# Edge slots in seven groups of 512 destinations instead of five of 640

## What was changed

Groups become 512 destinations, so there are seven (the last has 53 nodes), 175 buckets and 61 steps. A tile of a round takes four large matmuls and four one-hots a step. The first stage and the layers have one-hots of 128 x 512 and one matmul a subtile, and seven PSUM banks of sums in place of five and a remainder. Keys no longer fit in the sort's positive range and are coded with the sign bit; the histogram's bucket one-hot has 175 columns.

```diff
-DST_BLOCKS = 5
-DST_GROUPS = HI // DST_BLOCKS
+DST_BLOCKS = 4
+DST_GROUPS = -(-HI // DST_BLOCKS)
 DST_NODES = DST_BLOCKS * P
 BUCKETS = DST_GROUPS * HI
 FILLS = BUCKETS + 3 * DST_GROUPS
-TILE, QUADS, STEPS1 = BANK, 4, 58
+TILE, QUADS, STEPS1 = BANK, 4, 61
...
-FILLER = BUCKETS * P + KEY_BIAS
-TABLE_BLOCKS = HI
+
+FILLER = BUCKETS * P
+KEY_ZERO = 88 * P
+TABLE_BLOCKS = DST_GROUPS * DST_BLOCKS
...
+        def key_bits(link, to, key, below):
+
+            V = nc.vector
+            link(V.tensor_scalar(below, key, float(KEY_ZERO), -1.0, ALU.is_lt, ALU.mult))
+            link(V.tensor_scalar(to, key, -float(KEY_ZERO), None, ALU.add))
+            link(V.tensor_tensor(to, to, below, ALU.bitwise_xor))
+            link(V.tensor_scalar(to, to, float(KEY_BIAS), None, ALU.add))
+            link(V.tensor_scalar(to, to, ID_BITS, None, ALU.logical_shift_left))
+            link(V.tensor_scalar(below, below, 31, None, ALU.logical_shift_left))
+            link(V.tensor_tensor(to, to, below, ALU.bitwise_or))
...
-            ramp = sb("ramp", [P, P], F32, own)
-            ramp16 = sb("ramp16", [P, P], BF16, own)
+            ramp = sb("ramp", [P, BUCKETS], F32, own)
+            ramp16 = sb("ramp16", [P, BUCKETS], BF16, own)
...
-                    def key_of(to, of):
-
-                        link(V.tensor_scalar(of, of, ID_BITS, None, ALU.logical_shift_right))
-                        link(V.tensor_scalar(to, of, -float(KEY_BIAS), float(BUCKETS * P - 1), ALU.add, ALU.min))
+                    def key_of(of):
+
+                        below = key_below[0:of.shape[0], 0:of.shape[1]]
+                        link(V.tensor_scalar(below, of, 0.0, -1.0, ALU.is_lt, ALU.mult))
+                        link(V.tensor_scalar(of, of, 1, ID_BITS + 1, ALU.logical_shift_left, ALU.logical_shift_right))
+                        link(V.tensor_scalar(of, of, -float(KEY_BIAS), None, ALU.add))
+                        link(V.tensor_tensor(of, of, below, ALU.bitwise_xor))
+                        link(V.tensor_scalar(of, of, float(KEY_ZERO), float(BUCKETS * P - 1), ALU.add, ALU.min))
...
# first stage (and the layers, with message in place of found)
-                                    nc.tensor.matmul(to[0], found[c % 2][:, i, :], dst_hot[n % HOTS1][:, 0:BANK], start=False, stop=False)
-                                    nc.tensor.matmul(to[1], found[c % 2][:, i, :], dst_hot[n % HOTS1][:, BANK:DST_NODES], start=False, stop=False).then_inc(added, 1)
+                                    nc.tensor.matmul(to, found[c % 2][:, i, :], dst_hot[n % HOTS1][:, :], start=False, stop=False).then_inc(added, 1)
...
# rounds
-                        FINDS = (range(0, 4), range(4, 6), range(6, 7), range(7, 9))
+                        FINDS = (range(0, 4), range(4, 6), range(6, 8))
...
-                                dve.wait_ge(tile_done, (k - 1) * QUADS)
+                                dve.wait_ge(tile_done, (k - 1) * QUADS if k < STEPS1 else TILES)
...
-                            for b in range(3 if k < STEPS1 else 0):
+                            for b in range(2 if k < STEPS1 else 0):
                                 hot_block(k, b)
                             rise_by_weight(k - 2)
                             if k < STEPS1:
-                                hot_block(k, 3)
+                                hot_block(k, 2)
                             scan_best(k - 2)
                             if k < STEPS1:
-                                hot_block(k, 4)
+                                hot_block(k, 3)
                             turn_best(k - 2)
```

## The program it belongs to

```python
def _L1_gnn_ref(signal, weights, edge_src, edge_dst, itr):      # itr = 10
    def step(f, _):
        up = jnp.maximum(f[edge_dst] - f[edge_src], 0.0) * jnp.sqrt(weights)[:, None]
        inf_norm = jnp.maximum(jax.ops.segment_max(up, edge_src, num_segments=n), 0.0)
        return (f + inf_norm, None)
...
x = layernorm(x + segment_sum(x[src], dst))          # _L0
x = layernorm(x + _L1(x, edge_weight, src, dst, 10))
x = layernorm(x + _L2(x, ...))                       # 3 layers, each a weighted segment_sum by dst
x = layernorm(x + _L3(x, ...))                       # MLP of each edge, mean by dst
```

## Baseline

| | before |
|---|---|
| median of 3 runs | 10016.51 us (10013.99 to 10047.27) |
| profiled execution, its time | 10024.13 us |
| its span | 10022.4 us |
| TensorE / VectorE / ScalarE / GpSimd busy | 63% / 67% / 39% / 31% |
| ten rounds, from the end of the first to that of the last (line 1518) | 3006.7 to 7007.9 us, 444.6 us a round |

### Profiler output for the unedited kernel

How to read it: one execution, slowest core, us unless ns; L and a number is a source line. 1 busy time by engine, 2 the same in 40 slices (tenths; PEclk the granted TensorE clock), 3 DMA queues, 4 the chain that set the end, 5 groups by cost and what they waited for, 6 DMA issues and landing times. The chain is left out here.

```text
span 10022.4 us, 140860 instructions
## 1 busy us (share of the span) xinstructions
PE 6274.0 (63%) x41452; PEld 3101.0 (31%) x41922; DVE 6736.1 (67%) x11394; ACT 3917.2 (39%) x5017; POOL 3060.0 (31%) x2943
## 2 busy tenths in 40 slices
PE   3100210039788787879778797878677778455555
PEld 2100210025333343434334343433343434222222
DVE  8864820039687788778778787878787989633333
ACT  0000000012455455545445555545675767223223
POOL 0047057740132232323232232323000000455553
PEclk9999965569899899989889898989999999777777
DMA  2000000024666666667666676766221212101110
GB/s 80 3 13 1 4 18 9 9 60 152 189 214 211 199 223 209 217 199 230 194 201 220 200 231 202 225 199 213 67 62 54 66 52 66 22 18 25 22 21 23
DMA packets 493714, 1158.29 MB, mean 116 GB/s; under 512 B 115153, under 2 KB 150649, under 8 KB 492678
## 3 DMA queue, kind: packets, MB, share of 16 engines
q1 hardware_dynamic: 241952, 815.85, 25.5%
q10 hardware_dynamic: 157440, 298.89, 8.4%
q0 software_dynamic: 93568, 33.84, 2.8%
HBM read 932.28 MB, written 216.20 MB: 115 GB/s over the span
## 5 line engine op out<-in xcount | busy, mean ns | idle before, releaser
L1396 PE MATMUL acc<-dst_hot,parts 128*128 128x512 bf16 x11130 | 2920.2, 388 | 699.1 <-issue 464.2
L1455 ACT ACTIVATE parts_out<-acc 96x1024 bf16<-96x1024 f32 x2320 | 2338.7, 1019 | 2110.2 <-PE acc L1407 1798.8
L1360 POOL DMA_INDIRECT group_best<-best_dram,best_row x1250 | 1338.3, 1071 | 3123.0 <-SPq L1326 2772.3
L1271 DVE TENSOR_SCALAR dst_hot<-dst_rows,node_f 128x2048 bf16<-128x2048 int16 x2910 | 2051.1, 740 | 260.3 <-PE acc L1407 209.5
L1396 PEld LDWEIGHTS acc<-dst_hot,parts 128*128 x11600 | 1057.9, 99 | 1941.1 <-issue 833.0
L905 POOL DMA_INDIRECT gathered<-table_dram,source_index x719 | 729.5, 1015 | 2142.2 <-POOLq L152 1631.5
L300 POOL DMA_INDIRECT got<-edges_dram,record_index x928 | 962.0, 1037 | 840.2 <-DVEq L768 548.8
L1678 PE MATMUL sums_by_dst<-dst_hots,edge_message 128*96 128x512 bf16 x2436 | 880.4, 399 | 282.7 <-DVE dst_hots L1767 279.3
L1407 PE MATMUL acc<-source,parts 128*128 128x128 bf16 x9280 | 926.0, 223 | 12.6 <-issue 7.9
L1215 DVE TENSOR_SCALAR dst_hots_first<-node_row,dst_col 128x640 bf16<-128x640 int16 x928 | 321.9, 387 | 817.9 <-remote 545.1
L1407 PEld LDWEIGHTS acc<-source,parts 128*128 x9280 | 641.9, 99 | 651.4 <-issue 386.7
(11 more groups left out here) (373 smaller groups left out, 7783.7 us busy)
## 6 DMA issues: line engine op xcount, KB each, us to landing
dst_rows<-step_dst_dram SPq DMA_DIRECT2D x582, 512.0 KB, 4.9
source<-source_dram SPq DMA_DIRECT2D x582, 512.0 KB, 10.5
best_dram<-best_out ACTq DMA_DIRECT2D x580, 256.0 KB
factor<-step_weight_dram ACTq DMA_DIRECT2D x560, 256.0 KB
sources<-source_dram SPq DMA_DIRECT2D x174, 512.0 KB, 3.6
src_rows<-step_src_dram SPq DMA_DIRECT2D x58, 512.0 KB
source_dram<-source_made SPq DMA_DIRECT2D x58, 512.0 KB
group_best<-best_dram,best_row POOLq DMA_INDIRECT x1250
```

The lines of the kernel that those rows point to most:

```text
L1271: nc.vector.tensor_scalar(hot[k % 2][b][:, :], index_rows[k % 3][:, :], node_f[:, b:b + 1], None, ALU.is_equal).then_inc(hot_ready, 1)
L1360: pool.indirect_dma_start(group_best[:, g, h, :], None, best_dram, bass.IndirectOffsetOnAxis(ap=best_row[:, i:i + 1], axis=0)).then_inc(en ...
L1396: nc.tensor.matmul(acc[n % 3][:, 0:TILE], blocks[b], hot[k % 2][b][:, q * TILE:(q + 1) * TILE], start=(b == 0), stop=(b == DST_BLOCKS - 1))
L1455: act.activation(moved[n % (2 * QUADS)][:, :], acc[n % 3][0:SPLIT, :], ACT.Copy).then_inc(tile_moved, 1)
```

## A guess before measuring

It took rounds as bound by nearly full TensorE and VectorE, with DMA at 0.78. Setup +120, rounds -110 and the rest -20 gave about -10 us: 10005 us, range 9880 to 10120.

## Timing with the edit

Run time went up by 7.2%.

The changed kernel takes 10760.66 us (median of 10 runs) against 10021.78 us. The ratio is 1.0717, 95% interval 1.0689 to 1.0745; it leaves out one of the ten runs, which fell in a slower state of the chip (11978.31 us). The profiled executions have spans of 10760.1 us and 10022.4 us.

What follows compares the result with a forecast made beforehand.

Steps and rivals of the forecast that it cites:

- 120 us for setup: Setup: 64 us for record gathers, 44 us for the histogram's bucket one-hot and some 12 us for key coding.
- 11 us off each of ten rounds: Rounds: each falls from 444.6 us to 433 us, 110 us less in all.
- 20 us off the rest: First aggregation and the three layers: together they give back some 20 us through a smaller one-hot.
- 345 us of steps: Each round: 61 steps at 5.65 us take 345 us, against 58 steps and 360 us before.
- 42 us of stalls: Each round: stretches where all engines run less take 42 us, against some 40 us before.
- 46 us at the turn from one round to the next: Turn of each round: 46 us against some 44 us before, for two more maxima of 0.99 us.
- the strongest way to the other side: Rounds: stalls grow with 175 gathers or transfers hold steps at 5.9 us; no gain, 10120 us; slower given 0.28.
- 5.65 us from 6.2 us a step: Steps of the rounds: engine time leaves some 5.2 us, DMA share rises to about 0.86; 5.65 us was taken.
- the stretch of the record gathers: Tail of setup, where GpSimd alone works: 48 more record gathers at 1.33 us each add 64 us.
- the wider one-hot of the buckets: Setup's histogram, VectorE full: 3500 elements in place of 2500 cost 1.1 us more, 40 times, 44 us.
- key coding: Setup: coding the keys adds some 12 us.
- 5% more subtiles: First aggregation and layers: these eat most of the gain from the other one-hot (0.327 us) shrinking by a fifth.

## Afterwards

### Why the prediction was wrong

The prediction added 120 us for setup, took 11 us off each of ten rounds and 20 us off the rest, and came to no change; the kernel became 740 us slower. Setup came out near its price; the rounds failed. A round was to be 345 us of steps, 42 us of stalls and 46 us at the turn from one round to the next, 433 us; it became 365 us of steps (at the 5.98 us a step that they take without gathers), 90 us of stalls and 56 us at the turn, 511 us. The stalls are the term that missed most.

1. **The main cause: the gathers of a round are not free.** During a round GpSimd issues an indirect DMA, a gather, for each bucket, 175 in place of 125. The prediction let the round's stalls grow from 40 to 42 us; that they might grow with the gathers was named as the strongest way to the other side, but priced as a round that gains nothing. In fact the kernel before with only 50 gathers a round added is 5.2% slower (51.7 us a round), and the changed kernel with 50 of its gathers left out falls from 10761 to 10087 us, its round from 511.1 to 444.2 us. Without any gathers, the round of the changed kernel is 407.6 us and that of before 396.4 us, so the gathers cost 103.5 us against 48.2: 55 of the 66.5 us by which a round grew (point 4 has the other 11). In the steps themselves, whose mean went from 5.98 to 7.45 us with the gathers in the changed kernel and from 6.17 to 6.87 us in the one before, that is 61 x (7.45 - 5.98) = 90 us against 58 x (6.87 - 6.17) = 41 us; the rest is at the turn of the round.

2. **How they cost it.** It is not GpSimd's time, which waits for work through half of the rounds, and not the bytes: 50 added gathers of two rows each cost 44.9 us a round, those of 128 rows 51.7 us. While gathers are issued, the semaphore increments by which TensorE reports a finished tile come late. In one stall of the third round they were recorded 5.3 and 4.2 us after their tiles, within 0.1 us of each other; between 3500 and 6500 us 128 of 1337 come within 0.5 us of the one before, though tiles never end within 1.08 us of each other, and without gathers every one is recorded within 0.02 us of its tile's end.

   So ScalarE, TensorE and VectorE stand still one after the other. ScalarE's wait that no engine's record explains is 327 us of 3000 in the changed kernel, 161 us before, 362 us in the kernel before with 50 more gathers, 58 us in the changed kernel with 50 fewer, and none without gathers. TensorE's granted clock falls as well, over nine rounds to 0.86 from the 0.95 without gathers, and TensorE is busy 23 us longer a round for the same matmuls. The mark of these stalls was on the page of before: 286 us of VectorE's waits ahead of its weighing (of 10 rounds) were put down to no engine. The prediction read the stalls as all but fixed.

   The Trainium skill, "DMA: Bandwidth & Descriptors", section "Anatomy of one DMA — SWDGE (gpsimd) path", says of descriptor generation that one can emit many descriptors before the added cost shows. The trace agrees: GpSimd is busy 0.95 us with a gather of 128 rows and 0.88 us with one of two.

3. **Runs of gathers.** The 125 gathers of before cost 0.39 us each, but each of the 50 more 1.03 us when added to that kernel, and 1.34 us in the changed kernel. The traces show a difference between them: the first two gathers of a run back to back delay next to nothing. Of the tiles that ended during one of these, ScalarE, though idle, took up more than 0.5 us late none of 166 in the changed kernel and 7 of 210 before; during a fourth gather, 60 of 87 and 22 of 49. What the gathers cost in the steps (the mean step over that of the same kernel without gathers, times the steps) goes with the number of those that stand third or later in their run while tiles still run:

   | kernel | such gathers a round | cost in the steps of a round |
   |---|---|---|
   | changed, 50 gathers left out | 43 | 27 us |
   | before | 50 | 41 us |
   | changed, gathers held back | 77 | 68 us |
   | changed | 89 | 90 us |
   | before, 50 gathers of two rows added | 98 | 83 us |
   | before, 50 gathers added | 101 | 90 us |

   The change makes runs longer: its seventh group has 53 nodes but 25 buckets, which end close together, and runs of up to 18 arise, 11 of the 18 from that group. Holding each of the 175 gathers back for a tile of its own took the kernel from 10761 to 10532 us, but broke up few of the runs. What 175 gathers would cost if they were kept apart is not shown.

4. **The step did not follow the engines.** The prediction took 5.65 us from 6.2 us a step, since a fifth of the large matmuls and one-hots goes. Without gathers a step went from 6.17 to 5.98 us, and 61 of them (365 us) are longer than 58 (358 us): a gain of 15 us a round became a loss of 7 us. The prediction followed the engines' busy time; two other things lie close behind it. One is TensorE's own work between matmuls, to find its blocks: with it taken out as well, the median step fell from 5.97 to 5.55 us. The other is the loads: then the mean still stayed at 5.96 us, as VectorE's waits for loaded rows and weights rose from 62 to 297 us in 3500. The change leaves the bytes of a step as they were. Whether the DMA engines were at their limit, at a share of 0.73 to 0.81 and some 260 GB/s, or the loads were issued too late is open: slices of 7.5 us reached 320 GB/s, and SyncE, which issues two of the three loads of a step, stood 2419 of 3300 us waiting for stores to land.

5. **Setup was nearly right.** It was priced at 120 us and cost 137 us: the stretch of the record gathers, 48 more of them, grew by 71 us (64 predicted), the wider one-hot of the buckets cost 42 us (44), and the rest, key coding among it, some 24 us (12).

6. **First stage and layers were mis-sized.** 20 us were to come back, 68 us did: 17 us in the first stage and 51 us in the three layers. The prediction let 5% more subtiles eat most of a one-hot that is a fifth smaller, which does not come out of its own figures (0.8 x 61 / 58 leaves 16% less); and the one-hot shrank by a tenth. In the layers VectorE is busy 1312 of 1491 us, and a one-hot went from 0.327 to 0.293 us busy, 14 a step: 58 x 14 x 0.327 = 266 us a layer became 61 x 14 x 0.293 = 250 us.

That gathers in the rounds cause the loss is shown by the runs that add and remove them, and that TensorE's increments come late while gathers run back to back by the records of the traces. Why they do is open: whether GpSimd's work on a gather or the 32 DMA packets that each sends, with two rows as with 128, is at the root, the runs do not separate. Nor do the records tell whether other engines' increments are delayed too, since part of theirs is missing.

### What to carry to other kernels

Count the DMAs that GpSimd issues inside a tight loop as a cost to the other engines, even where GpSimd itself has idle time: here about a microsecond for each that lengthens a run of them, and next to nothing for the first two of a run. A finer partition that saves matmuls but adds gathers can lose. Look for waits that no engine explains and see whether GpSimd is issuing then. And when engines and transfers are all near full, price the step by the loads and by the sequencer's work between matmuls too: at a DMA share of 0.78 a step here gained 0.2 us where 0.55 us was expected.

### What was not expected of the hardware

TensorE's semaphore increments are recorded within 0.02 us of a matmul's end for all tiles of the kernels without gathers (1796 and 1770 of them between 3500 and 6500 us), and up to several microseconds late while GpSimd issues indirect DMAs back to back; in one stall they came 5.3 and 4.2 us late and 0.09 us apart. The delay begins with the third DMA of a run: of the tiles that ended during a first or second one none of 166 was taken up late (7 of 210 in the kernel before), during a fourth 60 of 87 (22 of 49). An added indirect DMA of two rows, right behind another, costs the loop 0.90 us, one of 128 rows 1.03 us, though GpSimd is idle half of the time. Loads came late while the DMA engines moved 260 GB/s at a busy share of 0.74 to 0.80.
